# The feed-forward chain out of the first stage of a fused transformer layer, and 21 pieces of row maxima ahead of slot 0 in place of 26

## The chip, the core and the metric

The kernel runs on one core of a Trainium2 chip. The metric is the device time of one execution in microseconds, lower is better. TensorE (PE) does the matrix products, VectorE (DVE), ScalarE (ACT) and GpSimd (POOL) work beside it, and SyncE (SP) issues all DMAs. The engines run their own instruction streams and meet only at semaphores.

## The reference

Two layers over x, 2048 tokens of width 128, 16 heads of width 64:

```
xn = layernorm(x)
x  = x + attn0(xn) + ffn0(xn)            # first layer
   attn0: q = rope(xn Wq), latent = xn Wd (64 wide), k = rope(latent Wku), v = latent Wvu
          softmax(q k^T / 8, causal) v, then Wo
   ffn0:  z = second normalisation of xn * gamma + beta
          w_q = clip(round(W / (mean|W| + eps)), -1, 1);  g = max|z|
          y = clip(z * 128 / g) @ w_q * (g * mean|W| / 128)
x  = x + attn1(layernorm(x)) + ffn1(...)  # second layer: small products and three cycles of a gelu network
```

Two numbers in it are maxima over everything: g = max|z|, which ffn0 needs before its product, and the largest entry of the products Wvu Wo, which the kernel uses to scale them for float16.

## The kernel before, in words

Nearly all time is attn0. The 16 heads are 8 pairs. Each head is 20 **units** (a chunk of 512 queries against two blocks of 128 keys), and a unit has a **slot** of the loop: 320 slots, 40 for a pair. Each engine walks the same list of slots by hand-written code and does its share.

In slot w, PE (`slot`) does the scores of unit w+3 (`LAG`) in two halves (L569, L570, and L573 on the diagonal), the values of unit w (24 short products, L587 to L591), and the works of the slot. **Works** use a ring of four PSUM banks (`WK`): pieces of the row maxima of a later head (`max_piece` L547, read by DVE at L971 or L975), the rotations of the next pair's queries and keys (`rope`, L535 to L540, DVE L1017 to L1025, ACT `high`, POOL `low`), the maxima turned into a row (`mrow`, L556, DVE L985, then a DMA by SP into QM), and the output product of a finished pair (`turn` and `outs`). Before PE fills a bank it waits until the bank's last reader is done. ACT takes the exponential (L1235), POOL the low part of the probabilities (L1389). `works_of_slot` says which works a slot has: a `first` list ahead of the scores' first half, a `second` list between the two halves.

**Row maxima.** The scores of a head are shifted by their row maxima, computed ahead as 40 pieces a head (`PIECES`). 26 pieces (`AHEAD * PER_SLOT`) stand before slot 0, then two in each slot.

**The first stage** is what stands before slot 0 (`PROLOGUE`): layernorm and its transposes, the scales of the weights (am_ready, `maxima(0, 3)`, L862 to L876), the 16 rotations of pair 0, then the 26 pieces. The first three units' scores stand after pieces 21, 22 and 23 (`SCORES_AFTER`). Woven into it is the feed-forward chain: the transposes of z (L511, `ffn_transposes`, after rope 13), their copies on ACT (L1292, `ffn_copy`), the products Wvu Wo (L499), the maximum of z (L917), of the products (L920), spreading both over the partitions (L449, L454, L457), the scales (L929 to L944), POOL's scaling and clipping of z (L1378, L1380), four products of z with the weights (L521, after pieces 16, 17, 18 and 20), added to x into ACC by DVE (L957), and three small products for the second layer (`coupling`, L487, L491, after pieces 22, 23 and 24).

SP is one queue. After the last rotation of pair 0 it issues, in the order of its code, the second half of the keys of head 0 (L374), KL (L391), the two halves of `stack(0, 1, ...)` for head 1 (12 DMAs each, L352 to L362), and only then the rows of head 0's maxima, `mrow(0, 0)` and `mrow(0, 1)` (L367). The first scores wait for `mrow(0, 0)`:

```
                        if a == SCORES_AFTER:
                            pe.sem_inc(unit_summed, PBUF)
                            pe.wait_ge(first_low, 64)
                            pe.wait_ge(kl_ready, 1)
...
                            if k0 == 0:
                                pe.wait_ge(mrow_stacked[c % 2], 16)
```

Of the kernel before, what the change touches and what calls it, by code (L numbers as in the profile page):

```python
# [67 lines left out]
ROPE_SLOTS = (0, 3, 9, 13, 15, 19, 21, 23)  # L68
ROPE_PARTS = ((0, 0), (0, 1), (1, 0), (1, 1), (0, 2), (0, 3), (1, 2), (1, 3))
# [4 lines left out]

def rope_of_slot(w, lag):

    ahead, at = divmod(w - lag, SLOTS)
    if w < lag or at not in ROPE_SLOTS or ahead + 1 >= PAIRS:
        return None
    return ROPE_SLOTS.index(at), ahead + 1  # L80


def pieces_of_slot(w):

    return [divmod((w + AHEAD) * PER_SLOT + j, MAXES) for j in range(PER_SLOT) if (w + AHEAD) * PER_SLOT < H * MAXES]


def works_of_slot(w):

    first, second = [], []  # L90
    for e, p in pieces_of_slot(w - 1):
        if p in CHUNK_MAXED:
            second.append(("mrow", CHUNK_MAXED[p], e))
    for (e, p), place in zip(pieces_of_slot(w), (first, second)):
# [5 lines left out]
    for lag, kind in ((TURN_LAG, "turn"), (OUT_LAG, "out")):  # L100
        e, u = divmod(w - lag, UNITS)
        if 0 <= e < H and e % 2 and u in CHUNK_END:
            first.append((kind, CHUNK_END[u], e))
    return first, second
# [3 lines left out]
for _p in range(AHEAD * PER_SLOT):  # L108
    PROLOGUE += [("max", _p)] + ([("mrow", CHUNK_MAXED[_p])] if _p in CHUNK_MAXED else [])
# [9 lines left out]
RING = [0] + [1 + (len(PROLOGUE) + j) % FIRST_WORK_BANKS for j in range(FIRST_WORK_BANKS)]  # L119
BANKS = [1 + n % FIRST_WORK_BANKS if n < len(PROLOGUE) else RING[(n - len(PROLOGUE)) % WORK_BANKS]  # L120
         for *_, n in ALL_WORKS]
FFN_AFTER = (16, 17, 18, 20)
SCORES_AFTER = 21
COUPLING_AFTER = (22, 23, 24)


def build(nc, x, wqT, wkT, wv, woT, mats, cols, rows, cosT, sinT, out):
    with ExitStack() as ctx:
# [59 lines left out]
        AMX = sb("AMX", [P, 2])  # L188
        DG = sb("DG", [3, 2, 3])
# [39 lines left out]
        XM = (OU, WK[:, 0, :])  # L229
        FFN_BANKS = (OU, RS, OU, RS)  # L230
# [20 lines left out]
        am_turned, dg_ready, am_spread = sem("am_turned"), sem("dg_ready"), sem("am_spread")  # L251
        rd_ready, var2_ready, std2_ready = sem("rd_ready"), sem("var2_ready"), sem("std2_ready")
# [60 lines left out]
        def bank_read(kind, a, e):  # L313
# [8 lines left out]
            return (turn_low, chunk(e // 2, a) + 1) if kind == "turn" else (acc_ready, NCH + chunk(e // 2, a) + 1)  # L322
# [111 lines left out]
        def _(pe):  # L434
# [11 lines left out]
            def turn_maxima(k, n):  # L446

                pe.wait_ge(am_ready, k + 1)
                pe.transpose(XM[k][0:n, 0:P], AM[:, 3 * k:3 * k + n], mat(IDENT)).then_inc(am_turned, 1)  # L449

            def spread_maxima(k, n):

                pe.wait_ge(dg_ready, k + 1)
                mm = pe.matmul(XM[k][:, P:P + n], ONES[0:n, :], DG[0:n, k, 0:n], start=True, stop=True,  # L454
                               skip_group_check=True)
                if k:
                    mm = pe.matmul(XM[k][:, P + n:P + n + 1], ONES[:, :], AM[:, 5:6], start=True, stop=True,  # L457
                                   skip_group_check=True)
                mm.then_inc(am_spread, 1)

            turn_maxima(0, 3)
            spread_maxima(0, 3)
# [18 lines left out]
            def coupling(k):  # L481

                if k == 0:
                    pe.wait_ge(rest_in, 48)
                    pe.wait_ge(gg_used, 2)
                    pe.wait_ge(acc_ready, NCH)
                    pe.matmul(RS[:, 0:D], mat(V1), mat(Q1), start=True, stop=True).then_inc(m1_ready, 1)  # L487
                else:
                    pe.wait_ge(m1_copied, k)
                    lhs, rhs = ((M1[:, 0, :], mat(WO1T)), (mat(Q1T), M1[:, 1, :]))[k - 1]  # L490
                    pe.matmul(RS[:, 0:D], lhs, rhs, start=True, stop=True).then_inc(m1_ready, 1)  # L491

            def latent_to_model():

                pe.wait_ge(g_in, 32)
                pe.wait_ge(lats_used, 2)
                for h in range(H):
                    q0, n = h % 2 * L, h // 2
                    mm = pe.matmul(GG_BANKS[n // 4][q0:q0 + L, n % 4 * D:(n % 4 + 1) * D], WV[:, h, :], WO[:, h, :],  # L499
                                   start=True, stop=True, skip_group_check=True)  # L500
                    if h % 8 == 7:
                        mm.then_inc(gg_ready, 1)

            def ffn_transposes():
                pe.wait_ge(z_scaled, NT)
                pe.wait_ge(latt_used, NCH)
                for c in range(NCH):
                    if c == NCH - 1:
                        pe.wait_ge(zt_copied, 1)
                    for t in range(4):  # L510
                        mm = pe.transpose(ZT_BANKS[c][:, t * P:(t + 1) * P], Z[:, 4 * c + t, :], mat(IDENT))  # L511
                    mm.then_inc(zt_ready, 1)

            def ffn(c):
                pe.wait_ge(wf_ready, 1)
                pe.wait_ge(gg_used, 2)
# [86 lines left out]
            def outs(c, n, pair_):  # L603

                at = slice(pair_ * D, (pair_ + 1) * D)
                pe.wait_ge(turn_low, chunk(pair_, c) + 1)
                for t in range(4):
# [70 lines left out]
            def work(kind, a, e, n):  # L678
# [38 lines left out]
            for n, (kind, a) in enumerate(PROLOGUE):  # L717
# [3 lines left out]
                if kind == "rope":  # L721
# [9 lines left out]
                    if not kind_ and a % 2:  # L731
                        latent(c)
                    if a == 2 * ROPES - 5:
                        latent_by_token()
                    if a == 2 * ROPES - 3:
                        ffn_transposes()
                    if a == 2 * ROPES - 1:
                        latent_to_model()
                elif kind == "max":
# [5 lines left out]
                    if a == 0:  # L745
                        turn_maxima(1, 2)
                    if a == 1:
                        spread_maxima(1, 2)
                    if a in COUPLING_AFTER:
                        coupling(COUPLING_AFTER.index(a))  # L750
                    if a in FFN_AFTER:
                        ffn(FFN_AFTER.index(a))
                    if a == SCORES_AFTER:
                        pe.sem_inc(unit_summed, PBUF)
# [11 lines left out]
            pe.wait_ge(m1_copied, 3)  # L766
# [4 lines left out]
            pe.wait_ge(acc_ready, PAIRS * NCH + NCH)  # L771
# [35 lines left out]
        def _(v):  # L807
# [51 lines left out]
            v.wait_ge(std2_ready, 1)  # L859
            v.reciprocal(RD2[:, :], SD[:, :]).then_inc(rd2_ready, 1)  # L860
# [3 lines left out]
            v.tensor_reduce(AM[:, 2:3], WKU[:, :], AX.X, ALU.max, apply_absolute_value=True).then_inc(am_ready, 1)  # L864

            def maxima(k, n):

                v.wait_ge(am_turned, k + 1)
                link(v.tensor_reduce(AMX[0:n, k:k + 1], XM[k][0:n, 0:P], AX.X, ALU.max))
# [8 lines left out]
            maxima(0, 3)  # L878
            split(1)
# [26 lines left out]
            def coupling(k):  # L906

                v.wait_ge(m1_ready, k + 1)
                if k == 0:
                    v.tensor_tensor(M1[:, 0, :], RS[:, 0:D], mat(BLK), ALU.mult).then_inc(m1_copied, 1)  # L910
                else:
                    v.tensor_copy(M1[:, 2 - k, :], RS[:, 0:D]).then_inc(m1_copied, 1)

            def other_maxima():

                v.wait_ge(zt_copied, NCH)
                v.tensor_reduce(AM[:, 3:4], ZT[:, :], AX.X, ALU.max, apply_absolute_value=True)  # L917
                for q in range(2):
                    v.wait_ge(gg_ready, q + 1)
                    last = v.tensor_reduce(AMX[:, q:q + 1], GG_BANKS[q], AX.X, ALU.max, apply_absolute_value=True)  # L920
                link(last)
                v.tensor_reduce(AM[:, 4:5], AMX[:, 0:2], AX.X, ALU.max)
                v.wait_ge(rest_in, 48)
                v.tensor_reduce(AM[:, 5:6], mat(W_FFN), AX.X, ALU.add, apply_absolute_value=True).then_inc(am_ready, 1)

            def scales():

                v.wait_ge(am_spread, 2)
                link(v.tensor_scalar(AMG[:, 3:6], XM[1][:, P:P + 3], 1e-30, None, ALU.max))  # L929
                link(powers_of_two(4, 5))  # L930
                link(v.tensor_scalar(SC[:, 6:7], IV[:, 4:5], 1.0, None, ALU.mult))
                v.reciprocal(SC[:, 2:3], AMG[:, 3:4]).then_inc(gg_scale, 1)
                v.wait_ge(gg_scale, 1)
                v.tensor_scalar(SC[:, 2:3], SC[:, 2:3], QB, None, ALU.mult).then_inc(z_scale, 1)
                v.tensor_scalar(SC[:, 7:8], EX[:, 1:2], EX[:, 4:5], None, ALU.mult)
# [535 lines left out]
```

## Time and profile before

| | |
|---|---|
| median of 3 runs | 830.23 us (827.59 to 831.59) |
| the profiled execution's own time | 829.89 us |
| its span | 828.1 us, so 1.8 us lie around the span |
| mean granted TensorE clock | 0.967 of 2.4 GHz |
| busy | PE 92%, POOL 80%, DVE 80%, ACT 59% |
| PE over 99 to 180 us | 80.52 of 81.00 us busy |
| slot 0 on PE | from 94.63 us |

A row of the trace gives the start in the span, the duration, the engine, the line and what is written from what. What stands in brackets behind it is how long the engine was idle before it, and whose result ended that. Neighbouring instructions of one line are merged ("x4").

### The profile page before, as it was taken

The page shows a single profiled execution, that of the slowest core. Times are in us where ns is not written, and L with a number is a line of the kernel's source. Part 1 is how long each engine was busy: PE and PEld are TensorE (multiplying, and loading weights), DVE is VectorE, ACT ScalarE, POOL GpSimd, SP SyncE. Part 2 cuts the span into 40 slices and gives each one's busy share as a digit, 9 for nine tenths or more (in the row PEclk, how much of TensorE's full clock was granted, in tenths as well). Part 3 has the DMA queues.
Part 4 walks back from the last instruction along what each step waited for, and adds up shares of the span by engine and source line. Part 5 has one row for each costly group of instructions (what it writes and reads, how often), then busy time and mean ns, then how long its engine had stood idle before and what let it go on. Part 6 is the DMA issues. An engine that isn't in the chain of part 4 may idle for free.

```text
span 828.1 us, 24642 instructions
## 1 busy us (share of the span) xinstructions
PE 763.4 (92%) x9952; PEld 507.0 (61%) x9952; DVE 660.6 (80%) x1599; ACT 486.4 (59%) x847; POOL 662.2 (80%) x715
## 2 busy tenths in 40 slices
PE   2746799999999999999999999999999999999668
PEld 1323466676666666766676667666776667677335
DVE  6865588878887889788978898889888988774674
ACT  7540366666666666566666666566656565667533
POOL 1744499989999899989998989898989998999000
PEclk9965799999999999999999999999999999999979
DMA  9331001121102110220113011301130112100223
GB/s 260 96 83 38 1 3 40 27 53 40 36 20 58 47 25 17 53 66 11 31 42 76 3 40 41 78 3 40 40 75 6 40 38 56 28 3 2 51 61 93
DMA packets 28354, 37.72 MB, mean 46 GB/s; under 512 B 8400, under 2 KB 13648, under 8 KB 28240
## 3 DMA queue, kind: packets, MB, share of 16 engines
q1 hardware_dynamic: 28240, 36.14, 17.4%
q8 instruction: 79, 1.29, 0.7%
q14 instruction: 35, 0.29, 0.1%
HBM read 6.69 MB, written 1.05 MB: 9 GB/s over the span
## 4 chain that ended last, share of the span: by engine, by line
PE 70%; DVE 18%; issue 5%; ACT 5%; POOL 2%; DMA 0%; ACTq 0%; DVEq 0%
PE ST L569 12%; PE ST L570 11%; PE WK L547 11%; PE OO L589 6%; PE OO L587 6%; PE OO L591 6%; DVE MP L975 4%; DVE WK L1017 2%; DVE XN L1020 2%; DVE WK L971 2%; DVE XN L1025 2%; PE WK L599 1%; PE ST L573 1%; PE WK L535 1%; PE WK L536 1%
## 5 line engine op out<-in xcount | busy, mean ns | idle before, releaser
L1389 POOL TENSOR_TENSOR PL<-PR 128x512 f16<-128x512 f32 (+3 forms) x640 | 564.0, 913 | 72.0 <-ACT PR L1235 68.6
L1235 ACT ACTIVATE PR<-ST,SC 128x512 f32<-128x512 f32 (+3 forms) x640 | 377.3, 621 | 222.7 <-PE ST L570 130.0
L975 DVE TENSOR_REDUCE MP<-WK 128x1 f32<-128x512 f32 x384 | 260.5, 685 | 75.7 <-PE WK L547 74.0
L587 PE MATMUL OO<-LS,PR 128*128 128x65 f16 x2176 | 230.9, 192 | 0.5 <-POOL PL L1389 0.2
L589 PE MATMUL OO<-LS,PR 128*128 128x64 f16 x2176 | 230.4, 193 | 0.0
L591 PE MATMUL OO<-LS,PL 128*128 128x65 f16 x2176 | 229.8, 192 | 0.0
L547 PE MATMUL WK<-KK,QS 128*128 128x512 f16 (+3 forms) x640 | 225.0, 354 | 2.7 <-DVE MP L975 1.7
L569 PE MATMUL ST<-QS,KK 128*128 128x512 f16 (+3 forms) x640 | 222.7, 348 | 2.2 <-ACT PR L1235 0.3
L570 PE MATMUL ST<-QM,KL 65*128 65x512 f16 (+3 forms) x640 | 223.7, 350 | 0.0
L587 PEld LDWEIGHTS OO<-LS,PR 128*128 128x128 bf16 x2176 | 201.8, 97 | 28.1 <-POOL PL L1389 0.9
L589 PEld LDWEIGHTS OO<-LS,PR 128*128 128x128 bf16 x2176 | 200.2, 97 | 23.2 <-issue 0.3
L591 PEld LDWEIGHTS OO<-LS,PL 128*128 128x128 f16 x2176 | 199.9, 98 | 0.0
L971 DVE CUSTOM_DVE_ANT_0 WK<-WK,WM 128x128 f32<-128x128 f32 (+3 forms) x256 | 124.7, 492 | 16.2 <-PE WK L547 15.3
L570 PEld LDWEIGHTS ST<-QM,KL 65*128 65x128 f16 x640 | 62.3, 97 | 47.3 <-issue 0.8
L569 PEld LDWEIGHTS ST<-QS,KK 128*128 128x128 f16 x640 | 62.1, 97 | 41.1 <-ACT PR L1235 14.6
L547 PEld LDWEIGHTS WK<-KK,QS 128*128 128x128 f16 x640 | 63.0, 99 | 34.9 <-DVE MP L975 4.2
L1364 POOL TENSOR_TENSOR SG<-XN,SG 128x512 f16<-128x512 f32 x56 | 64.9, 1159 | 0.0
L1226 ACT ACTIVATE SG<-XN 128x512 f16<-128x512 f32 x56 | 35.3, 630 | 44.5 <-DVE XN L1020 44.5
L573 PE MATMUL ST<-MK,IDB 128*128 128x128 bf16 x256 | 56.0, 219 | 0.0
L1017 DVE TENSOR_TENSOR WK<-WK,SIN 128x512 f32<-128x512 f32 x64 | 45.2, 706 | 0.9 <-PE WK L537 0.6
L1020 DVE TENSOR_TENSOR XN<-WK,XN 128x512 f32<-128x512 f32 x56 | 38.7, 691 | 1.9
L1025 DVE TENSOR_TENSOR XN<-WK,COS 128x512 f32<-128x512 f32 x56 | 38.0, 679 | 1.2 <-PE WK L537 0.9
(241 smaller groups left out, 823.1 us busy)
## 6 DMA issues: line engine op xcount, KB each, us to landing
KK<-SG SPq DMA_DIRECT2D x128, 64.0 KB, 2.0
QS<-SG SPq DMA_DIRECT2D x120, 64.0 KB, 2.0
QM<-SG SPq DMA_DIRECT2D x60, 64.0 KB, 2.0
KL<-SG SPq DMA_DIRECT2D x60, 64.0 KB, 2.0
SG<-COS SPq DMA_DIRECT2D x16, 128.0 KB, 2.3
X<-x SPq DMA_DIRECT2D x4, 256.0 KB, 3.8
COS<-cosT SPq DMA_DIRECT2D x2, 512.0 KB, 10.5
SIN<-sinT SPq DMA_DIRECT2D x2, 512.0 KB, 12.9
```

The lines of the kernel that those rows point to most:

```text
L547: pe.matmul(bank, QS[:, slot, t * P:(t + 1) * P], KK[:, slot, k:k + w], start=True, stop=True).then_inc(max_ready, 1)
L569: pe.matmul(ST[:, n, n0:CH], KK[:, slot, k * P:(k + 1) * P], QS[:, slot, q], start=True, stop=False)
L570: mm = pe.matmul(ST[:, n, n0:CH], KL[:, slot, k * P:(k + 1) * P], QM[:, slot, q], start=False, stop=not diagonal)
L573: mm = pe.matmul(ST[:, n, n0:n0 + P], IDB[:, :], MK[:, :], start=False, stop=True)
L587: pe.matmul(o, PH[:, b, j, ts], LS[:, k0 + j, 0:L + 1], start=(k0 + j + t == 0), stop=False, skip_group_check=True)
L589: pe.matmul(o[:, 0:L], PH[:, b, j, ts], LS[:, k0 + j, LOW:LOW + L], start=False, stop=False, skip_group_check=True)
L591: mm = pe.matmul(o, PL[:, b, j, ts], LS[:, k0 + j, 0:L + 1], start=False, stop=(k0 + j == 4 * c + t), skip_group_check=True)
L971: v.tensor_tensor_reduce(out=WK[:, bank_of(n), 0:w], in0=WK[:, bank_of(n), 0:w], in1=WM[:, CH - w:CH], scale=1.0, scalar=NEG, op0=ALU.add, ...
L975: v.tensor_reduce(best, WK[:, bank_of(n), 0:w], AX.X, ALU.max).then_inc(piece_done, 1)
L1235: act.activation(PR[:, g % PBUF, j, n0:CH], ST[:, scores_bank(g, j), n0:CH], ACT.Exp, scale=SC[:, 0:1]).then_inc(probs_ready, 1)
L1364: pool.tensor_tensor(SG[:, part + 1, cs], rb[:, k % RB_BUFS, :], SG[:, part, cs], ALU.subtract)\
L1389: pool.tensor_tensor(PL[:, b, j, n0:CH], PR[:, b, j, n0:CH], PH[:, b, j, n0:CH], ALU.subtract)\
```

## The change

The chain leaves the first stage in pieces. The transposes of z stand between the rotations 9, 10, 11 and 13, one chunk at a time. The products Wvu Wo stand after pieces 2 and 5 and are copied out of PSUM as float32 (`G32`, in XN). Everything that follows goes into slots: the maximum of the products at slots 24 and 25, spread at 26 and 28, their high and low parts at 30 to 32; the maximum of z at 64 to 70, spread at 72 and 76, its scaling on ACT and clipping on DVE at 104 to 111, the four products at 150 to 158 and the coupling at 190 to 196. The first add into ACC is now head 1's output, with x as its other input, at slots 34 to 37. ACC is free until then and serves as the buffer of pair 1's rotations, which move to slots 5 to 22. 21 pieces stand before slot 0 and slots 0 to 4 have three each, so from slot 5 on the pieces are where they were. The scores stand after pieces 16, 17 and 18. On DVE, the maxima of the weights no longer stand behind the reciprocal of the second normalisation, and on ACT the first half of z stands after the first latent copy. SP's list is the same, instruction for instruction.

```diff
+FIRST_ROPE_SLOTS = (5, 8, 10, 12, 15, 17, 20, 22)
+FIRST_PIECES, EARLY_PER_SLOT = 21, 3
+MODEL_AFTER = (2, 5)
+ZT_AFTER = (9, 10, 11, 13)
+FIRST_TURNS = ((32, 34), (33, 35), (35, 37))
+GG_MAX_AT, GG_HIGH_AT, GG_LOW_AT = (24, 25), 30, (31, 32)
+Z_MAX_AT, Z_SCALE_AT, Z_CLIP_AT = (64, 66, 68, 70), (104, 106, 108, 110), (105, 107, 109, 111)
+EXTRA = {26: ("peak", 0), 28: ("spread", 0), 72: ("peak", 1), 76: ("spread", 1),
+         150: ("ffn", 0), 152: ("ffn", 1), 156: ("ffn", 2), 158: ("ffn", 3),
+         190: ("net", 0), 192: ("net", 1), 196: ("net", 2)}
...
-FFN_AFTER = (16, 17, 18, 20)
-SCORES_AFTER = 21
-COUPLING_AFTER = (22, 23, 24)
+SCORES_AFTER = FIRST_PIECES - 5
...
             split(0)
-            v.wait_ge(std2_ready, 1)
-            v.reciprocal(RD2[:, :], SD[:, :]).then_inc(rd2_ready, 1)
             v.wait_ge(w_in[0], 16)
             v.tensor_reduce(AM[:, 0:1], WQ[:, :], AX.X, ALU.max, apply_absolute_value=True)
             v.wait_ge(w_in[1], 32)
             v.tensor_reduce(AM[:, 2:3], WKU[:, :], AX.X, ALU.max, apply_absolute_value=True).then_inc(am_ready, 1)
...
+            split(1)
+            v.wait_ge(std2_ready, 1)
+            v.reciprocal(RD2[:, :], SD[:, :]).then_inc(rd2_ready, 1)
...
+            def ffn(c, n):
                 pe.wait_ge(wf_ready, 1)
-                pe.wait_ge(gg_used, 2)
-                pe.wait_ge(z_ready, 1)
-                if c >= 2:
-                    pe.wait_ge(acc_ready, c - 1)
+                pe.wait_ge(z_ready, c + 1)
                 for t in range(4):
-                    mm = pe.matmul(FFN_BANKS[c][:, t * P:(t + 1) * P],
+                    mm = pe.matmul(WK[:, bank_of(n), t * P:(t + 1) * P],
...
                     if a == SCORES_AFTER:
+                        pe.wait_ge(gg_copied, 2)
+                        pe.wait_ge(zt_copied, NCH)
+                        pe.wait_ge(lats_used, 2)
...
-            pe.wait_ge(m1_copied, 3)
...
+                if w == GG_HIGH_AT:
+                    act.wait_ge(gg_scale, 1)
+                    for q in range(2):
+                        at = slice(q * CH, (q + 1) * CH)
+                        act.activation(GGH[:, at], G32[:, at], ACT.Copy, scale=SC[:, 6:7]).then_inc(gg_high, 1)
...
             for k in range(2 * NCH):
                 if k < NCH:
                     latent_high(k)
+                if k == 0:
+                    ffn_normalised(0, Z_BEFORE)
                 high(*divmod(k, NCH), k, 0, RB0)
-                if k == 0:
+                if k == 1:
                     ffn_normalised(Z_BEFORE, NT)
-                if k == 5:
-                    latent_copies()
+                if k == 4:
                     act.wait_ge(rest_in, 48)
-                if k == 6:
                     ffn_copy(0)
                     ffn_copy(1)
+                if k == 5:
                     ffn_copy(2)
-            ffn_copy(3)
+                    latent_copies()
+                if k == 6:
+                    ffn_copy(3)
...
-            pool.wait_ge(wf_ready, 1)
-            pool.wait_ge(z_scale, 1)
-            pool.tensor_scalar(ZT[:, :], ZT[:, :], SC[:, 2:3], QB - EPS, ALU.mult, ALU.min).then_inc(z_clipped, 1)
```

What stands on PE before, between pieces 15 and 22 of the row maxima (L547): the four products of z with the weights (L521), and only behind the last of them the scores of the first unit (L569 to L573).

```order
L521 MATMUL OO<-WT,XNT 128x128 x4
L547 MATMUL WK<-KK,QS 128x256
L521 MATMUL OO<-WT,XNT 128x128 x4
L547 MATMUL WK<-KK,QS 128x512
L521 MATMUL OO<-WT,XNT 128x128 x4
L547 MATMUL WK<-KK,QS 128x512
L547 MATMUL WK<-KK,QS 128x384
L521 MATMUL OO<-WT,XNT 128x128 x4
L547 MATMUL WK<-KK,QS 128x512
L569 MATMUL ST<-QS,KK 128x512
L570 MATMUL ST<-QM,KL 128x512
L573 MATMUL ST<-MK,IDB 128x128
```

What stands there on PE in the changed kernel (pieces are L577, mrow L586, scores L599 to L603), from the last pieces of chunk 1 on:

```order
L577 MATMUL WK<-KK,QS 128x512 x2
L586 MATMUL WK<-MA,NM 4x128
L577 MATMUL WK<-KK,QS 128x512 x2
L577 MATMUL WK<-KK,QS 128x128
L577 MATMUL WK<-KK,QS 128x512 x2
L599 MATMUL ST<-QS,KK 128x512
L600 MATMUL ST<-QM,KL 128x512
L603 MATMUL ST<-MK,IDB 128x128
```

Nothing of the feed-forward part is left between the pieces and the scores. The four products went to the loop: on PE in slot 150 one of them (L551, WK from the weights WT and z) now stands between a piece and the second half of a unit's scores, ahead of the values.

```order
L599 MATMUL ST<-QS,KK 128x512
L600 MATMUL ST<-QM,KL 128x512
L577 MATMUL WK<-KK,QS 128x256
L551 MATMUL WK<-WT,XNT 128x128 x4
L599 MATMUL ST<-QS,KK 128x512
L600 MATMUL ST<-QM,KL 128x512
L617 MATMUL OO<-LS,PR 128x65
```

In the rotations of pair 0's keys (L539, L540 before), PE had the transposes of z (L511) as one block:

```order
L539 MATMUL WK<-LT,WKH 128x512
L540 MATMUL WK<-LT,WKL 128x512
L511 MATMUL ST<-MA,XN 128x128 x8
L511 MATMUL WK<-MA,XN 128x128 x4
L511 MATMUL ST<-MA,XN 128x128 x4
L539 MATMUL WK<-LT,WKH 128x512
L540 MATMUL WK<-LT,WKL 128x512
```

Now the rotations are L569 and L570 and the transposes L544, a chunk after each of three rotations; only the fourth waits for a copy on ACT, and that is the copy of the first.

```order
L544 MATMUL ST<-MA,XN 128x128 x4
L569 MATMUL WK<-LT,WKH 128x512
L570 MATMUL WK<-LT,WKL 128x512
L544 MATMUL ST<-MA,XN 128x128 x4
L569 MATMUL WK<-LT,WKH 128x512
L570 MATMUL WK<-LT,WKL 128x512
L544 MATMUL WK<-MA,XN 128x128 x4
```

## Rows read from the trace of the kernel before

**Rows 1.** Busy us by stage: PE, PEld, DVE, ACT, POOL, granted clock, DMA.
```profile
84.00:94.50 10.50, 5.84 (x28) 2.76 (x26) 5.06 (x12) 3.16 (x6) 4.83 (x6) 0.83 0.01 2
94.50:99.00 4.50, 4.37 (x31) 2.17 (x32) 1.81 (x5) 1.32 (x2) 1.04 (x1) 0.55 0.00 0
99.00:180.00 81.00, 80.52 (x1144) 54.56 (x1141) 68.71 (x162) 50.49 (x88) 75.38 (x84) 1.00 0.10 24
```

**Rows 2.** All waits of PE from 98 to 745 us.
```profile
PE ST L569 <- ACT PR L1235: 0.3, 1, 0.3
```

**Rows 3.** Chain that ended last, in order of time: start, us, engine, line.
```profile
59.22 7.17 POOL XNT L1378
...
94.63 0.61 PE WK L547
...
442.32 0.61 ACT OTH L1252
...
528.18 0.61 ACT OTH L1252
```

**Rows 4.** Scales of the weights, in order of time.
```profile
4.50 0.95 SPq L333 DMA_DIRECT2D PR<-wkT  x1
...
17.23 1.74 DVE L864 TENSOR_REDUCE AM<-PR 128x1 f32<-128x1536 f32 x1
...
19.43 0.28 DVE L869 TENSOR_REDUCE AMX<-OO 3x1 f32<-3x128 f32 x1 [0.47 <-PE OO L449]
```

**Rows 5.** DMA issues: count, size of one, us from issue to landing.
```profile
PR<-wkT SPq DMA_DIRECT2D x1, 384.0 KB, 11.4
...
KK<-SG SPq DMA_DIRECT2D x4, 64.0 KB, 2.0
```

**Rows 6.** The last rotations of pair 0, in order of time.
```profile
41.24 0.58 ACT L1286 ACTIVATE LS<-OO 128x512 f16<-128x512 f16 x1
...
41.91 0.69 DVE L1020 TENSOR_TENSOR ACC<-WK,ACC 128x512 f32<-128x512 f32 x1
...
43.67 1.47 ACT L1292 ACTIVATE XNT<-ST,CO 128x512 f32<-128x512 f32 x2
44.52 0.72 PEld L511 LDWEIGHTS ST<-MA,XN 128*128 128x128 f32 x4 [2.85 <-ACT XNT L1292]
...
46.53 0.69 DVE L1025 TENSOR_TENSOR ACC<-WK,COS 128x512 f32<-128x512 f32 x1 [3.93 <-PE WK L540]
...
48.84 0.63 ACT L1226 ACTIVATE SG<-ACC 128x512 f16<-128x512 f32 x1 [3.03 <-DVE ACC L1020]
```

**Rows 7.** SP's queue after the last rotation.
```profile
49.49 2.41 SPq L374 DMA_DIRECT2D KK<-SG  x4
...
53.21 0.59 SPq L352 DMA_DIRECT2D QS<-SG  x1
...
68.41 23.76 SPq L367 DMA_DIRECT2D QM<-MT  x3
```

**Rows 8.** From the first scores into slot 1, in order of time.
```profile
83.75 0.15 PEld L569 LDWEIGHTS ST<-QS,KK 128*128 128x128 f16 x1
...
85.33 1.16 ACT L1235 ACTIVATE PR<-ST,SC 128x512 f32<-128x512 f32 x2 [25.36 <-PE ST L573]
...
98.98 0.38 PE L547 MATMUL WK<-KK,QS 128*128 128x512 f16 x1
...
99.19 0.38 PE L569 MATMUL ST<-QS,KK 128*128 128x512 f16 x1
```

**Rows 9.** DVE's last scales, and eight float32 products 128x128 near the end.
```profile
57.19 0.15 DVE L934 TENSOR_SCALAR SC<-SC 128x1 f32<-128x1 f32 x1
...
59.04 0.21 DVE L944 TENSOR_SCALAR SC<-AMG,SC 128x1 f32<-128x1 f32 x1
...
822.11 1.95 PE L658 MATMUL WK<-MA,PL 128*128 128x128 f32 x16
```

**Rows 10.** POOL's costliest shape, 100 to 700 us: count, busy, mean ns.
```profile
L1389 POOL TENSOR_TENSOR PL<-PR 128x512 f16<-128x512 f32 x393 | 397.9, 1041 | 39.4 <-ACT PR L1235 36.4
```

More of the change, by code:

```diff
@@ L72 @@
 CHUNK_PIECE = {min(p for p, (t, _, _) in enumerate(PIECES) if t // 4 == c): c for c in range(NCH)}
+MODEL_AFTER = (2, 5)
[6 more added lines that the diff above has]
+         190: ("net", 0), 192: ("net", 1), 196: ("net", 2)}
+FFN_PAIR = 3
 def rope_of_slot(w, lag):
     ahead, at = divmod(w - lag, SLOTS)
-    if w < lag or at not in ROPE_SLOTS or ahead + 1 >= PAIRS:
+    places = ROPE_SLOTS if ahead else FIRST_ROPE_SLOTS
+    if w < lag or at not in places or ahead + 1 >= PAIRS:
         return None
-    return ROPE_SLOTS.index(at), ahead + 1
+    return places.index(at), ahead + 1
 def pieces_of_slot(w):
-    return [divmod((w + AHEAD) * PER_SLOT + j, MAXES) for j in range(PER_SLOT) if (w + AHEAD) * PER_SLOT < H * MAXES]
+    if w < 0:
+        return []
+    done = [min(FIRST_PIECES + EARLY_PER_SLOT * v, (v + AHEAD) * PER_SLOT, H * MAXES) for v in (w, w + 1)]
+    return [divmod(p, MAXES) for p in range(*done)]
 def works_of_slot(w):
@@ L93, in works_of_slot @@
             second.append(("mrow", CHUNK_MAXED[p], e))
-    for (e, p), place in zip(pieces_of_slot(w), (first, second)):
+    for (e, p), place in zip(pieces_of_slot(w), (first, second, second)):
         place.append(("max", p, e))
@@ L99, in works_of_slot @@
             second.append(("rope", 2 * k + swapped, 2 * pair))
-    for lag, kind in ((TURN_LAG, "turn"), (OUT_LAG, "out")):
+    for n, (lag, kind) in enumerate(((TURN_LAG, "turn"), (OUT_LAG, "out"))):
         e, u = divmod(w - lag, UNITS)
-        if 0 <= e < H and e % 2 and u in CHUNK_END:
+        if 0 <= e < H and e % 2 and u in CHUNK_END and (e > 1 or CHUNK_END[u] == NCH - 1):
             first.append((kind, CHUNK_END[u], e))
+        for c in range(NCH - 1):
+            if FIRST_TURNS[c][n] == w:
+                first.append((kind, c, 1))
+    if w in EXTRA:
+        second.append((*EXTRA[w], 0))
     return first, second
 PROLOGUE = [("rope", r) for r in range(2 * ROPES)]
-for _p in range(AHEAD * PER_SLOT):
+for _p in range(FIRST_PIECES):
     PROLOGUE += [("max", _p)] + ([("mrow", CHUNK_MAXED[_p])] if _p in CHUNK_MAXED else [])
@@ L321, in bank_read @@
                 return mt_copied, chunk(e, a) + 1
-            return (turn_low, chunk(e // 2, a) + 1) if kind == "turn" else (acc_ready, NCH + chunk(e // 2, a) + 1)
+            if kind == "peak":
+                return dg_ready, a + 2
+            if kind == "spread":
+                return (gg_scale, 1) if a == 0 else (z_scale, 1)
+            if kind == "ffn":
+                return ffn_added, a + 1
+            if kind == "net":
+                return m1_copied, a + 1
+            return (turn_low, chunk(e // 2, a) + 1) if kind == "turn" else (acc_ready, chunk(e // 2, a) + 1)
         @block.sync
@@ L493, in latent_to_model @@
-            def latent_to_model():
+                lhs, rhs = ((mat(V1), mat(Q1)), (M1[:, 0, :], mat(WO1T)), (mat(Q1T), M1[:, 1, :]))[k]
+                pe.matmul(WK[:, bank_of(n), 0:D], lhs, rhs, start=True, stop=True).then_inc(m1_ready, 1)
+            def latent_to_model(half):
                 pe.wait_ge(g_in, 32)
-                pe.wait_ge(lats_used, 2)
-                for h in range(H):
+                pe.wait_ge(lats_used, half + 1)
+                for h in range(8 * half, 8 * half + 8):
@@ L498, in latent_to_model @@
                     q0, n = h % 2 * L, h // 2
-                    mm = pe.matmul(GG_BANKS[n // 4][q0:q0 + L, n % 4 * D:(n % 4 + 1) * D], WV[:, h, :], WO[:, h, :],
+                    mm = pe.matmul(GG_BANKS[half][q0:q0 + L, n % 4 * D:(n % 4 + 1) * D], WV[:, h, :], WO[:, h, :],
                                    start=True, stop=True, skip_group_check=True)
[L501 to L512, printed above, removed]
@@ L514, in ffn, with ffn_transposes @@
-            def ffn(c):
+                mm.then_inc(gg_ready, 1)
+            def ffn_transposes(c):
+                pe.wait_ge(z_scaled, 4 * c + 4)
+                pe.wait_ge(latt_used, min(c + 1, NCH - 1))
+                if c == NCH - 1:
+                    pe.wait_ge(zt_copied, 1)
+                for t in range(4):
+                    mm = pe.transpose(ZT_BANKS[c][:, t * P:(t + 1) * P], Z[:, 4 * c + t, :], mat(IDENT))
+                mm.then_inc(zt_ready, 1)
+            def ffn(c, n):
@@ L606, in outs @@
                 pe.wait_ge(turn_low, chunk(pair_, c) + 1)
+                if not pair_:
+                    pe.wait_ge(gg_used, 2)
                 for t in range(4):
@@ L691, in work @@
                     turn(a, n, e)
+                elif kind == "peak":
+                    peak(a, n)
+                elif kind == "spread":
+                    spread(a, n)
+                elif kind == "ffn":
+                    ffn(a, n)
+                elif kind == "net":
+                    net(a, n)
                 else:
@@ L876, in powers_of_two @@
                 return v.reciprocal(IV[:, a:b], EX[:, a:b])
-            maxima(0, 3)
-            split(1)
+            maxima(0, 3, OU)
             v.wait_ge(am_spread, 1)
@@ L914, in other_maxima @@
[L914 to L924, printed above, removed]
@@ L1045, in works @@
                         add_out(a, n, chunk(e // 2, a) + 1)
+                    elif kind == "peak":
+                        maxima(a + 1, 1, WK[:, bank_of(n), :])
+                    elif kind == "spread":
+                        (gg_scales, z_scales)[a](n)
+                    elif kind == "ffn":
+                        add_ffn(a, n)
+                    elif kind == "net":
+                        coupling(a, n)
             def stats(c):
-                v.wait_ge(acc_ready, (PAIRS - 1) * NCH + c + 1 + NCH)
+                v.wait_ge(acc_ready, (PAIRS - 1) * NCH + c + 1)
                 for t in range(4 * c, 4 * c + 4):
@@ L1081, in slot @@
                 works(second)
+                for at, step in ((GG_MAX_AT, gg_max), (GG_LOW_AT, gg_low), (Z_MAX_AT, z_max), (Z_CLIP_AT, z_clip)):
+                    if w in at:
+                        step(at.index(w))
                 if w == TOTAL - 1:
```

195 lines of the change are left out of this document (109 added, 86 removed).

## The prediction

> **What bounds the kernel now.** I read the busy time by stage first. From 99 us on PE is busy 80.52 of 81.00 us at the full clock, POOL 75.38 and DVE 68.71 [rows 1]. The list of PE's waits has one entry of 0.3 us for the whole loop [rows 2], so the loop is PE's: 40 slots take 528.18 - 442.32 = 85.86 us, 2.15 us each [rows 3], and what PE is given more there costs its own length, what it is given less comes back. Ahead of slot 0 it is otherwise. PE is busy 5.84 of the 10.50 us from 84 us on [rows 1], and the chain of the last end runs there through POOL's scaling of z (7.17 us from 59.22) and DVE before it comes to the piece with which slot 0 starts, at 94.63 us [rows 3]. So the question is when slot 0 starts, and what the loop is given to carry.
>
> **The front.** The maxima of the weights need the second half of wkT. It is issued at 4.50 [rows 4] and lands 11.4 us later [rows 5], at 15.9; the maximum over it takes 1.74 us. Before, it started at 17.23 [rows 4]; now it starts on the landing and ends at 17.6 in place of 19.0. Behind it DVE now has a split (0.69, the size of DVE's row in [rows 6]) and a small reciprocal (estimated 0.25), so the next step, at 19.43 before [rows 4], starts at about 18.5: 0.9 us earlier, not 1.3. Bounds 0 and 1.3.
>
> **The rotations.** DVE stood idle for 3.93 us ahead of the next to last pair of rotations' works, since PE sat in the block of z's transposes, whose last four waited 2.85 us for ACT's copy [rows 6]. With the transposes spread out, the one that waits needs the copy of chunk 0, which ACT makes right after the fourth rotation's high part. The idle goes, and DVE is done 0.9 + 3.9 = 4.8 us earlier. What is late next is ACT: from 41.24 - 0.9 = 40.3 it has one copy of z (0.74, half of the 1.47 for two), four latent copies (0.58 each with overlap, 2.0 together), a high part (0.6) and the last copy of z (0.7) ahead of the last high part [rows 6]. That is 44.4, against 48.84 before: 4.4 us earlier. Bounds: 0.9, if ACT's added copies eat it all, and 4.8.
>
> **SP decides the first scores.** The last high part lets SP issue 4 DMAs of keys (49.49), 2 of KL, then from 53.21 the 24 of head 1, and only then, at 68.41, the row of maxima that the first scores need [rows 7]. That is 19 us of issuing without a gap, 0.63 us for each. Before, it was hidden: the scores came at 83.75 [rows 8], behind POOL and the products. Without the chain it lies open. The row goes out at 68.41 - 4.4 = 64.0. No row shows how long a row of 1 KB takes to land; the nearest is 2.0 us for 64 KB [rows 5], and I take it, with bounds 1.0 and 3.0. First scores at **66.0**. The pieces are not in the way: 17 of them at no more than 0.7 us, begun about 46, with two turns of maxima into rows at about 1 us, are done by 59. So PE should stand idle for some 7 us there. If SP issued head 1's DMAs behind the row this gap would go, but its list is unchanged.
>
> **From the first scores to slot 0.** Before, 94.63 - 83.75 = 10.9 us, with the last product's add and the three coupling products in between. Now only three units of scores and four pieces are left. The first exponential starts 1.6 us after the first weights, two take 1.16 us [rows 8]. Each further half waits for the exponential two halves back; at half the clock a product of 512 columns costs 0.43 us, twice the 0.21 between the starts at 98.98 and 99.19 [rows 8]. Units 1 and 2 end at about 5.0 us and two pieces follow: **5.8 us**, bounds 4.5 and 8. Slot 0 starts at 71.8 in place of 94.63: **-22.8 us**.
>
> **What the loop carries more, on PE.** 16 float32 products of 128x128 (slots 150 to 158): eight of them take 1.95 us with the last one's tail [rows 9], so some 0.22 each, 3.6 us. Three more of the coupling, 0.7. Five pieces of 512 columns, 1.1. One row of maxima, two transposes and three tiny products for the spreads, an estimated 0.3 together, bounds 0.2 and 1.0. Sum **+5.7 us**. Slots 0 to 4 have three pieces for DVE as well, at most 2.1 us a slot of 2.15, and no rotations, so I cost them nothing beyond PE's part. Slot 0 itself ran at 0.55 of the clock and took 98.98 - 94.63 = 4.35 us [rows 1, 8]; after its pause PE will start low again, so this comes back unchanged and cancels.
>
> **What it carries more, on DVE, ACT and POOL.** DVE gets some 16 operations of 128x512 at 0.7 us, two sets of scales (that of z some 2.1 us, as from 57.19 to 59.25 [rows 9], the other about 1) and small ones: 16 us over 170 slots, and 3.4 us for the pieces. DVE idles 12.3 us in 81 [rows 1], 0.33 us a slot, more where no rotations stand, and all of these are there. PE only waits once DVE is about four works behind, some 2.5 us. The scales of z at slot 76 come close to that, and three products of slot 26, 28 and 72 wait on DVE's work of the slot before. I take **+1.0 us** for all stalls; below it is 0, and from above 19, if DVE's added time were all exposed. ACT's two high parts at slot 30 (1.2 us) lie in its idle time, 30 us in 81 [rows 1].
>
> One rule speaks against hiding this. POOL's subtraction of 128x512 takes 1041 ns on the mean, so a slot of full blocks costs POOL 2.08 of 2.15 us [rows 10], and the new low parts of the products read two SBUF operands where they read PSUM before. The Trainium skill (SBUF — State Buffer, "Who interferes with whom") has such a DVE instruction, and one in a two-port mode, hold POOL's reads off for its whole length. By that rule the two low parts and four clips would cost POOL up to 4 us in two places, and the sum would rise by as much, to 818, if none of it fell in POOL's own idle time. POOL has 5.6 us of that in 81 [rows 1] and is two units ahead of PE, so my sum leaves it out.
>
> **Sum.** The profiled execution took 829.9 us, 0.3 below the median of the runs. 829.9 - 22.8 + 5.7 + 1.0 = 813.8; in terms of the median **814**.
>
> **Rivals.**
> - *The rotations don't gain.* ACT's copies and the high parts get into each other's way and SP starts only 0.9 us earlier. For it: ACT has 4.0 us of copies between the last three high parts. Against: it idled 3.03 us before the last [rows 6]. Price 3.5 us: 817.5.
> - *DVE backs up in the loop.* The added scales and maxima leave it four works behind beside the turns, and PE stands in 6 to 12 us. For it: DVE is 85% busy. Against: rows 2, not a wait on DVE in 647 us, rotations included. 819 to 825.
> - *More is saved.* Landing in 1 us, slot 0 after 4.5 us, no stalls, the small products free: 814 - 1.0 - 1.3 - 1.0 - 0.7 = 810, and at 1.2 us more from the clock rising early in slot 0, 809.
> - *Slower: the clock stays low.* PE comes out of a pause of 7 us at 66 us and, with the exponentials setting its pace, is granted half the clock through the first slots. Slot 0 shows the price, 4.35 us against 2.15 [rows 3, 8]. Each more slot at half the clock costs 2.1 us, so the change is worth nothing from about 8 slots (16.1 / 2.1) and slower by over 0.5% from 10: 834 and more. Against: before, PE had stages as loose (0.83 from 84 us) and one slot brought the clock back [rows 1]. The Trainium skill (TensorE: Matmul & The Clock Gate, "HAM oscillation — how this bites in real kernels") describes kernels that fall back again and again because each wait is long; by that rule the pause costs only its own restart, since behind it no wait is long.
> - *It doesn't do what it says.* A wait left in the first stage on a chain now in the loop would hang, not cost; what remains (copies of the products and of z ahead of the scores) is done by 56 us.
>
> **How the numbers follow.** Forecast (809.5 to 818) 0.63; rotations don't gain, or POOL held off (to 820) 0.12; DVE backs up (to 826) 0.11; more saved (below 809.5) 0.09; no change 0.03; slower 0.02. The likeliest is 814. What this measurement can tell from no change is about 0.5%, 4.2 us, so all but the last two are faster: 0.95. The range 807 to 822 leaves out half of "more saved", half of "DVE backs up", and the last two, 0.15.
>
> **What would show it.** DVE without the idle of 3.9 us ahead of the last rotations; the last high part at 44 to 45; SP's first row of maxima at 64; PE idle for some 7 us until 66, waiting for that DMA, clock low; slot 0 at 72; from there on PE at 99% and 5.7 us more in the loop, with next to no waits. Wrong if slot 0 starts later than 77 or PE's waits in the loop sum to over 4 us.

## The result, and the profile after

The changed kernel takes **815.39 us** at the median of 4 runs (813.25 to 818.18), the kernel before 829.8 (827.59 to 831.59): a ratio of 0.9844, 95% interval 0.9812 to 0.9876. Forecast were 814 and faster. The profiled execution took 814.05 us with a span of 812.3.

The stages ahead of the loop, busy us of PE, PEld, DVE, ACT and POOL, then granted clock and DMA, against [rows 1]:

```profile
50.00:57.00 7.00, 4.92 (x12) 1.00 (x10) 6.07 (x18) 1.71 (x3) 0.00 (x0) 0.50 0.42 105
57.00:64.30 7.30, 0.03 (x1) 0.02 (x1) 0.77 (x2) 0.00 (x0) 0.00 (x0) 0.50 0.36 91
64.30:69.60 5.30, 5.29 (x20) 2.22 (x21) 1.18 (x3) 2.75 (x6) 2.76 (x5) 0.55 0.00 0
```

DVE's last maxima end at 57.8 us; from there to 64.3 nothing runs but SP and the DMA engines. The same place in order of time (start, us, engine, line; in brackets the idle before and what ended it), which answers to [rows 6, 7, 8]:

```profile
42.23 0.81 ACT L1368 ACTIVATE XNT<-ST,CO 128x512 f32<-128x512 f32 x1
42.90 0.66 ACT L1291 ACTIVATE SG<-ACC 128x512 f16<-128x512 f32 x1
...
47.30 0.59 SPq L389 DMA_DIRECT2D QS<-SG  x1
...
62.50 11.79 SPq L404 DMA_DIRECT2D QM<-MT  x3
64.28 0.10 PEld L599 LDWEIGHTS ST<-QS,KK 128*128 128x128 f16 x1 [7.75 <-issue]
64.31 0.58 PE L599 MATMUL ST<-QS,KK 128*128 128x512 f16 x1 [7.28 <-DMA QM<-MT]
...
69.24 0.76 PE L577 MATMUL WK<-KK,QS 128*128 128x512 f16 x3
...
71.78 0.38 PE L577 MATMUL WK<-KK,QS 128*128 128x512 f16 x1
```

The last high part of the rotations (L1291) stands at 42.90, right behind a copy of z and without idle, where it had waited 3.03 us for DVE [rows 6]. SP issues head 1's 24 DMAs from 47.30 and then, at 62.50, the row of maxima. PE waits 7.28 us for exactly that DMA. The first scores come at 64.3. The three merged pieces at 69.24 are pieces 19, 20 and 21, and 21 belongs to slot 0: slot 0 begins at about 69.6 and slot 1 at 71.78, against 94.63 and 98.98 [rows 3, 8].

What the loop then costs more is read from one mark a pair, the row "ACT OTH" on the chain that ended last: the last chunk's `turn` of each pair. After:

```profile
162.25 0.61 ACT OTH L1318
249.55 0.61 ACT OTH L1318
336.19 0.61 ACT OTH L1318
425.62 0.61 ACT OTH L1318
512.15 0.61 ACT OTH L1318
598.02 0.61 ACT OTH L1318
```

And before, beside the two in [rows 3]:

```profile
184.78 0.61 ACT OTH L1252
270.62 0.61 ACT OTH L1252
356.48 0.61 ACT OTH L1252
...
614.03 0.61 ACT OTH L1252
```

| stretch | before | after | more | what is new in it |
|---|---|---|---|---|
| slot 1 to mark 1 | 85.80 | 90.47 | 4.67 | pieces, a row of maxima, the moved rotation, the products' maximum, their scale, high and low parts, later turns |
| mark 1 to 2 | 85.84 | 87.30 | 1.46 | maximum and scale of z |
| mark 2 to 3 | 85.86 | 86.64 | 0.78 | scaling of z on ACT, clips on DVE |
| mark 3 to 4 | 85.84 | 89.43 | 3.59 | four products of z |
| mark 4 to 5 | 85.86 | 86.53 | 0.67 | coupling |
| mark 5 to 6 | 85.85 | 85.87 | 0.02 | nothing |
| mark 6 to the end | 214.07 | 214.28 | 0.21 | nothing |

Slot 1 is 27.2 us earlier, 11.4 us are given back, the span is 15.8 us shorter. Of the 11.4, 0.65 are not new work: three products of a rotation stood in slot 0 before and stand behind slot 1 now. Of the five pieces, 0.4 us lie in slot 0 and 0.7 in the first stretch of the table.

### The profile page after: what moved, and what is told of

The parts are those of the page before. It is cut to its first block, busy times and chain, and to the rows that moved or that the text cites. A ratio compares the mean times of both kernels' runs of the same rounds, so it can differ in the third digit from the quotient of the medians.

```text
span 812.3 us, 24674 instructions
## 1 busy us (share of the span) xinstructions
PE 758.1 (93%) x9955; PEld 503.4 (62%) x9955; DVE 661.5 (81%) x1611; ACT 491.6 (61%) x853; POOL 651.5 (80%) x713
## 4 chain that ended last, share of the span: by engine, by line
PE 68%; DVE 19%; issue 5%; ACT 4%; SPq 3%; DMA 2%; ACTq 0%; DVEq 0%
PE ST L599 12%; PE ST L600 11%; PE WK L577 10%; PE OO L619 6%; PE OO L617 6%; PE OO L621 6%; DVE MP L1029 5%; DVE WK L1078 2%; DVE WK L1025 2%; DVE XN L1081 2%; DVE XN L1086 1%; PE ST L603 1%; DMA PR<-wkT 1%; PE WK L565 1%; PE WK L567 1%
## 5 line engine op out<-in xcount | busy, mean ns | idle before, releaser
L599 PE MATMUL ST<-QS,KK 128*128 128x512 f16 (+3 forms) x640 | 223.0, 348 | 9.8 <-DMA QM<-MT 7.3
L577 PE MATMUL WK<-KK,QS 128*128 128x512 f16 (+3 forms) x640 | 222.3, 351 | 4.6 <-DMA KK<-SG 4.0
L1025 DVE CUSTOM_DVE_ANT_0 WK<-WK,WM 128x128 f32<-128x128 f32 (+3 forms) x256 | 124.7, 492 | 22.2 <-PE WK L577 21.4
L599 PEld LDWEIGHTS ST<-QS,KK 128*128 128x128 f16 x640 | 62.1, 97 | 49.7 <-ACT PR L1300 15.4
L577 PEld LDWEIGHTS WK<-KK,QS 128*128 128x128 f16 x640 | 62.4, 98 | 36.9 <-issue 5.6
L603 PE MATMUL ST<-MK,IDB 128*128 128x128 bf16 x256 | 56.5, 221 | 0.0
L1444 POOL TENSOR_TENSOR SG<-XN,SG 128x512 f16<-128x512 f32 x48 | 55.7, 1160 | 0.0
L1291 ACT ACTIVATE SG<-XN 128x512 f16<-128x512 f32 x48 | 30.3, 631 | 38.6 <-DVE XN L1081 38.6
L1025 DVE DVE_READ_ACCUMULATOR2_ANT MP<- 128x1 f32 x256 | 35.7, 140 | 0.1
L1081 DVE TENSOR_TENSOR XN<-WK,XN 128x512 f32<-128x512 f32 x48 | 33.2, 692 | 1.6
```

Of the source, the lines that this page charges most:

```text
L577: pe.matmul(bank, QS[:, slot, t * P:(t + 1) * P], KK[:, slot, k:k + w], start=True, stop=True).then_inc(max_ready, 1)
L599: pe.matmul(ST[:, n, n0:CH], KK[:, slot, k * P:(k + 1) * P], QS[:, slot, q], start=True, stop=False)
L603: mm = pe.matmul(ST[:, n, n0:n0 + P], IDB[:, :], MK[:, :], start=False, stop=True)
L1025: v.tensor_tensor_reduce(out=WK[:, bank_of(n), 0:w], in0=WK[:, bank_of(n), 0:w], in1=WM[:, CH - w:CH], scale=1.0, scalar=NEG, op0=ALU.add, ...
```

## The experiments

The changed kernel was run once more as the measure of three others.

> The changed kernel once more, as the measure for the three that run beside it. Both theories: 814 to 816 us, first scores at about 64 us, waiting for the DMA of the first row of maxima.

Measured: 815.92 us (813.1 to 818.26), ratio to before 0.9837, interval 0.9813 to 0.986. First scores at 65.06, 5.63 us of waiting for the DMA of the row.

**SP's rows early.** Two lines change their place:

```diff
             stack(0, 1, 0)
-            stack(0, 1, 1)
             mrow(0, 0)
             mrow(0, 1)
+            stack(0, 1, 1)
             mrow(0, 2)
```

> The changed kernel, with SP's two rows of maxima issued between the two halves of head 1's stack instead of behind both. Theory (SP's queue decides the first scores): the row goes out at about 55 in place of 62.5 us and lands 1.8 us later, PE comes to the scores from its 17 pieces at 57, so they start at 57 in place of 64.3 and the kernel is 7 us faster, 807 to 808. Rival (the idle of PE at 57 to 64 is only cover, and head 1's keys, now 1.3 us later, or POOL and ACT in the first slots are the next bound): 1 to 2 us faster at most.

Measured: 808.81 us (808.29 to 809.22), ratio 0.9753, interval 0.9733 to 0.9773, wholly below that of the changed kernel: 7.1 us faster. In its trace the row goes out at 55.16, and PE goes from its pieces into the scores without a wait, at 58.49 us where 57 were expected:

```profile
56.07 1.16 PE L577 MATMUL WK<-KK,QS 128*128 128x512 f16 x3
57.49 1.21 PE L577 MATMUL WK<-KK,QS 128*128 128x512 f16 x2 [0.25 <-DVE MP L1029]
58.49 0.63 PE L599 MATMUL ST<-QS,KK 128*128 128x512 f16 x1
```

The second half of head 1's list starts at 57.27 in place of 54.90 us, since SP now also waits for the second row, and it holds nothing up: from the first scores to mark 1 it is 97.06 us, against 98.06 in the changed kernel. The theory stands, the rival falls. What comes last before the scores is now PE's own list of pieces. Run again beside another kernel:

> The changed kernel with SP's rows of maxima early, once more, as the measure for the next: 808 to 809.5 us, the second half of wkT landing at 14.6 to 16.6 us, first scores at 58 to 60.

Measured: 806.67 us (805.26 to 811.18), ratio 0.9735, interval 0.9707 to 0.9764. First scores at 58.90.

**The same edit in the kernel before.**

> The kernel before with the same edit of SP's list: the two rows of maxima between the halves of head 1's stack. Theory (there the feed-forward chain decides and SP's queue is hidden behind it): no change, 829 to 831 us, slot 0 at 94 to 95 us. Rival (SP's queue costs in any case): up to 7 us faster.

Measured: 827.88 us against 827.23, ratio 1.0005, interval 0.9981 to 1.003. No change, though its row went out at 60.35 in place of 68.41. SP's queue costs something only once the chain is gone. The verdict rests on the medians of 10 and 13 runs, not on the two traces: the profiled execution was the slowest of its ten (831.85), and slot 0 stands at 96.60 in it, where 94 to 95 were expected. PE had 0.50 of the clock from 84 to 94 us there, against 0.84 in the trace before.

**26 pieces ahead of slot 0 again.**

```diff
-FIRST_PIECES, EARLY_PER_SLOT = 21, 3
+FIRST_PIECES, EARLY_PER_SLOT = 26, 3
```

> The changed kernel with 26 pieces ahead of slot 0 again, two in every slot, scores behind piece 21. Theory (SP's queue decides): the five pieces fall into PE's idle time ahead of the scores, which stay at about 64.3 us, and the loop carries five products of 0.21 us less: 1 us faster than the changed kernel, so 21 for 26 gained nothing. Rival (the pieces decide when the scores start): first scores 3 us later, 2 us slower.

Measured: 814.57 us (814.2 to 815.97), ratio 0.9825, interval 0.9805 to 0.9846. That overlaps the changed kernel's, so the time alone tells only that nothing is lost. The trace tells the rest: the first scores still wait for the row (4.86 us, at 63.45), and from them to mark 1 it is 96.15 us (159.60 - 63.45) in place of 98.06 in the changed kernel run beside it (163.12 - 65.06). Fewer pieces ahead of slot 0 gained nothing here and put 1.9 us into the loop, where 1 us was expected: the pieces (1.1) and the turn of a row of maxima with its wait (0.65).

> Both edits: SP's rows early and 26 pieces ahead. Theory: with the row out of the way the pieces on DVE are the bound, 5 of 0.62 us, so the scores come at about 60 and this is 3 us slower at slot 0 and 1 us better in the loop: 2 us slower than rows early alone, 809 to 810. Rival (PE has room in either case): the same as rows early alone, or 1 us faster.

Measured: 808.66 us (806.52 to 811.56), ratio 0.9749, interval 0.9725 to 0.9773: the same as rows early alone, where 2 us more were expected. Its trace has the expected parts. From the last high part to the first scores it is 17.4 us (45.21 to 62.62) in place of 15.3 (43.15 to 58.49), and from there to mark 1 95.87 in place of 97.06. That would make 0.9 us, which these runs cannot tell.

**The transposes as one block.** On PE all four behind rope 13, on ACT the latent copies first and then the copies of z, as before:

```diff
-                    if a in ZT_AFTER:
-                        ffn_transposes(ZT_AFTER.index(a))
...
+                    if a == 2 * ROPES - 3:
+                        for z in range(NCH):
+                            ffn_transposes(z)
```

> The changed kernel with the transposes of z and their copies as one block again, on PE behind rope 13 and on ACT behind the latent copies, as before. Theory (SP starts when the last rotation's high part is done): DVE's idle of 3.9 us is back, the last high part at 46 to 47 in place of 42.9 us, the first scores at 67.5 to 68, the kernel 3.5 to 4 us slower, about 818.5. Rival (the idle of PE ahead of the scores covers it): no change.

Measured: 819.19 us (817.92 to 820.69), ratio 0.991, interval 0.9885 to 0.9934, slower than both runs of the changed kernel. DVE's idle is back, and the last high part stands at 47.29:

```profile
40.29 0.69 DVE L1082 TENSOR_TENSOR ACC<-WK,ACC 128x512 f32<-128x512 f32 x1
44.98 0.69 DVE L1087 TENSOR_TENSOR ACC<-WK,COS 128x512 f32<-128x512 f32 x1 [4.00 <-PE WK L570]
```

The first scores came at 68.69. The 8.48 us that PE idles ahead of them cover nothing, since SP's queue starts with the last high part.

**DVE's front undone.** The reciprocal ahead of the maxima again, the split behind:

> The changed kernel with only DVE's front undone: the reciprocal of the second normalisation ahead of the maxima of the weights, a split behind them. Theory: the scales of the weights come at about 21.2 us in place of 19.2, everything up to the first scores moves by 2 us, first scores at 66.3. Rival (wkT's landing decides in both): less than 0.5 us.

818.13 us, a single run. The reciprocal of the scales, which ends the chain, stands at 20.61 us; in the changed kernel it stood at 19.02 and 19.52. The last high part is at 44.72, the first scores at 66.16, 1.1 to 1.9 us later. Both expectations missed: here it is less than 2 us and more than 0.5.

What the new order gives depends on when wkT lands. In the traces with the new order the reciprocal stands at 18.62 where the maximum over wkT began at 14.64 (rows early), but at 20.58 and 20.63 where it began at 16.61 and 16.66 (rows early again, and rows early with 26 pieces). Against 20.61, the last two gained next to nothing.

**The weights' DMAs first.** On top of rows early:

```diff
                 sp.dma_start(WKU[half * L:half * L + L, :], wkT).then_inc(w_in[1], 16)
+            sp.wait_ge(w_in[0], 16)
+            sp.wait_ge(w_in[1], 32)
```

> Rows early, and SP waits until wqT and wkT have landed before it issues the tables and everything behind them. Theory (in the changed kernel the front hangs on wkT, which shares the DMA engines with the loads issued behind it): wkT lands at 12 to 13 in place of about 15 us, DVE's two maxima run back to back from 12 to 15.6, and all that follows comes 1 to 2 us earlier, 807 us, with less spread between runs. Rival (the tables, delayed, are now the last to land ahead of the first rotation, or wkT was not slowed by them): no change or 1 to 3 us slower.

Measured: 808.69 us (805.86 to 810.17), ratio 0.9759, interval 0.973 to 0.9788. It overlaps rows early beside it, so no gain is shown. In its trace the maximum over wkT begins at 14.40 us, on the landing, where 12 to 13 were expected:

```profile
14.40 1.75 DVE L898 TENSOR_REDUCE AM<-PR 128x1 f32<-128x1536 f32 x1 [0.28 <-DMA PR<-wkT]
```

against, in rows early run again:

```profile
16.61 1.75 DVE L896 TENSOR_REDUCE AM<-PR 128x1 f32<-128x1536 f32 x1 [2.20 <-DMA PR<-wkT]
```

The first scores came 2.0 us earlier (56.85), the span was 1.6 us shorter, and the median of five was 2 us longer. Without the wait the maximum also began at 14.64 (rows early) and 14.76 us (26 pieces), so the two traces do not show that the wait brought the landing forward. Whether this order is worth anything stays open.

**Without the clips.** DVE only counts the semaphore up; the clipping of z is left out.

> The changed kernel without DVE's four clips of z at slots 105 to 111; the clipping is left out. Theory (the 0.8 us that the third pair's 40 slots took more, 86.64 in place of 85.86, though PE has no more work there, is DVE's lateness from the clips, which take 0.86 us at the median beside POOL): the third pair is back at 85.9 to 86.1. Rival (it is ACT's four scalings): stays at 86.6.

813.37 us, a single run. The stretch from mark 2 to mark 3, busy us of PE, PEld, DVE, ACT, POOL:

```profile
248.82:334.69 85.87, 85.59 (x1201) 58.04 (x1200) 73.46 (x175) 55.92 (x97) 78.95 (x89) 1.00 0.16 39
```

With the clips:

```profile
249.55:336.19 86.64, 85.93 (x1201) 58.08 (x1200) 75.66 (x179) 56.02 (x96) 79.56 (x89) 1.00 0.15 39
```

All 0.77 us are gone, with ACT's scalings still there. It was the clips, and of the four it was the first: laid beside the trace without clips, PE loses 0.25 us at the turn at 306.69, which waits for DVE's normalised output, and 0.53 at the turn of the maxima into a row at 308.15, both behind the clip at 305.0. Behind the other three it loses nothing.

**A constant in every run that waits for the row.** From the start of the last high part to the first scores:

| kernel | last high part | first scores | between |
|---|---|---|---|
| changed | 42.90 | 64.31 | 21.41 |
| changed, again | 43.63 | 65.06 | 21.43 |
| 26 pieces | 42.04 | 63.45 | 21.41 |
| block of transposes | 47.29 | 68.69 | 21.40 |
| front undone | 44.72 | 66.16 | 21.44 |
| no clips | 42.30 | 63.72 | 21.42 |
| rows early | 43.15 | 58.49 | 15.34 |
| rows early, again | 43.71 | 58.90 | 15.19 |
| weights first | 41.84 | 56.85 | 15.01 |
| rows early, 26 pieces | 45.21 | 62.62 | 17.41 |

Whatever changes ahead of it or in the pieces, the 21.4 us stay: they are SP's list, 30 DMAs and one landing. Where the row is moved up, in the last four lines, they shrink at once.

## Why the prediction was right, and where its terms were not

**The bound that opens.** Right. SP's queue decides the first scores: a wait of 7.28 us for the DMA (about 7 were forecast), 7.1 us gained by moving two lines, none by the same edit in the kernel before.

**The front: 0.9 us forecast, 2.0 measured.** The chain ends at 19.02 in place of 21.04, mostly since wkT landed at 15.0 and not at the 15.9 worked out from the trace before. The step took a landing from one execution for a constant. Over eight traces with DVE's new order and SP's loads issued alike, the maximum over wkT began between 14.64 and 16.66 us and the scales came at 18.62 to 20.63: a gain of 0.4 to 2.4 us, wider than the stated bounds of 0 and 1.3.

**The rotations: last high part at 44.4 forecast, 42.90 measured.** 1.1 of the 1.5 us is the front. ACT as the next one late was right: the part stands without idle behind the copy of z.

**SP to the first scores: 21.6 us forecast, 21.4 measured.** The row landed 1.8 us after its issue; 2.0 was taken from 64 KB.

**First scores to slot 0: 5.8 us forecast, 5.3 measured.** Slot 0 at 69.6 in place of 71.8.

**The clock of slot 0 cancels: wrong.** PE was granted 0.55 from 64.3 to 69.6 us and 1.00 behind, having worked through its scores nearly without idle (5.29 of 5.30 us). So slot 0 took 2.16 us in place of 4.35 [rows 8]. Slot 0 before also held three products of a rotation, 0.65 us at the full clock, which now come later; in their place it has 0.4 us more of pieces. At the full clock slot 0 before would have taken some 2.4 us, so some 1.9 us is the clock.

**The loop: 6.7 us forecast, 11.4 measured from slot 1.** Without the 0.65 of the rotation that only moved, and with the 0.4 of pieces in slot 0, it is 11.1. The four products were sized right (3.6, measured 3.59), so was the coupling (0.7, 0.67), and the five pieces (1.1). Two terms were not.
- *The small works on PE*, estimated at 0.3 us with bounds of 0.2 and 1.0. Spreading the scale of z over the partitions was 4 matmul instructions of one column each:

```profile
239.14 0.38 PE L577 MATMUL WK<-KK,QS 128*128 128x512 f16 x1
239.44 0.38 PE L498 MATMUL WK<-DG,ONES 1*128 1x1 f32 x2
239.75 0.38 PE L501 MATMUL WK<-AM,ONES 128*128 128x1 f32 x2
240.00 0.22 PE L599 MATMUL ST<-QS,KK 128*128 128x128 f16 x1
```

  A piece that starts at 239.14 would let the next product start at 239.36; it starts at 240.00. That is 0.64 us for four columns, as much as three products of 512. The other spread took 0.40, the turn of a maximum at slot 26 0.36 with its wait, the row of maxima in slot 1 0.65 with its wait. Together these are 2.1 us, and with the second turn 2.2, where the upper bound was 1.0.
- *The stalls*, estimated at 1.0 us. With the works above taken off, 3.6 us are left for them. The clips took 0.77 of it. PE's waits from 75 to 740 us are no longer one:

```profile
PE WK L586 <- DVE NM L1034: 1.3, 4, 0.3
PE ST L599 <- ACT PR L1300: 0.6, 2, 0.4
PE WK L641 <- DVE OTL L1053: 0.2, 1, 0.2
```

  The turn of the maxima into a row (`mrow`) waited for DVE at 144.03, 220.57 and 308.15, and at 73.03, ahead of this list, for another 0.38 us. The fourth in the list, at 732.64, is not new; the kernel before has it at 748.63. I had asked when PE would run out of PSUM banks, four works behind; `mrow` waits for DVE's last piece itself and meets its lateness at once. PE idled 1.95 of the 92.65 us from slot 0 to mark 1, against 0.48 of 90.15 before. Of that stretch's 4.7 us, the pieces are 0.7, the moved rotation 0.65 and the row, the turn and the spread above 1.4. Of the other 1.9, 1.0 is the rest of PE's added idle: waits for the exponential at 115.76 and 126.83 (0.37 and 0.23), for the maxima at 144.03 (0.32) and for the low part of head 1's output at 145.97 (0.25), less what PE idled before. Some 0.9 us are put down to nothing, and no run took them apart.

**The rule on SBUF** was left out of the sum as a cost to POOL. The trace shows a cost to both sides. The four clips, the two low parts, and POOL's subtractions around the low parts (139 to 146 us) and around the clips (304 to 319 us):

```profile
L1008 DVE TENSOR_SCALAR XNT<-XNT x4: 409/862/971, 305.0 to 317.0; 128x512 f32<-128x512 f32 x4
...
L975 DVE SCALAR_TENSOR_TENSOR GGL<-XN,SC,GGH x2: 919/1117/1315, 140.0 to 143.8; 128x512 bf16<-128x512 f32 x2
...
L1463 POOL TENSOR_TENSOR PL<-PR x7: 1037/1040/1489, 138.7 to 145.6; 128x512 f16<-128x512 f32 x7
...
L1463 POOL TENSOR_TENSOR PL<-PR x15: 396/1039/1227, 303.7 to 318.6; 128x512 f16<-128x512 f32 x12, 128x384 f16<-128x384 f32 x1, 128x256 f16<-128x256 f32 x1, 128x128 f16<-128x128 f32 x1
```

(shortest, median and longest in ns). The clip of 409 ns began at 313.19, while POOL stood idle; the three of 767 to 971 began with a subtraction of POOL under way. The low parts took 1.1 us at the mean, where before, reading PSUM, two took 1.41 together. But POOL lost time as well: the subtractions that followed the low parts took 1484 and 1489 ns, those that followed the three slow clips 1217 to 1227, where none of the 561 in the trace before took more than 1049 and none without the clips, from 302 to 317 us, more than 1041. POOL's part sums to some 1.5 us. The list of PE's waits above has none for POOL; what PE lost to the clips, 0.77 us behind the first, it lost to DVE's lateness. The Trainium skill (SBUF — State Buffer, "Who interferes with whom") says of a DVE instruction in a two-port mode and one of GpSimd that whichever issues first has the shared ports for its whole instruction while the other blocks. The rows agree with that in both directions, DVE held by the subtraction under way and the next subtraction held by DVE; no run here took POOL away to show the first.

**The sum.** Slot 0 was 2.2 us earlier than forecast, its clock gave 1.9, and the loop cost 4.4 more than forecast (11.1 in place of 6.7). The sum's 813.8 and the profiled 814.05 meet because the errors have opposite signs, not because each term was right: that the number was hit so closely is luck. The median of the runs is 815.39, against a forecast of 814. Of the rivals, "more is saved" came in part (landing, slot 0, clock) and so did "DVE backs up" (PE waited for DVE, but in `mrow` and for single results, and not four works behind); "the clock stays low" not at all: it rose before slot 0.

## What to carry to other kernels

When a chain leaves a critical stage, look for the queue that it covered: one in-order DMA queue with 24 transfers for later ahead of the one that is needed now was worth 7 us, found by adding up its issue times, and closed by moving two lines (806.7 to 808.8 us, against 815.4 to 815.9). Work spread into the loop of a saturated engine costs its length; what costs more than its length are tiny operations and every place where that engine waits on another's latest result instead of on a buffer.

## What was not expected of the hardware

Four float32 matmul instructions of one column each took PE 0.64 us at the full clock, against 0.22 for one product of 512 float16 columns. A clip of 128x512 between SBUF tiles took DVE 409 ns when it began with POOL idle and 767 to 971 with a subtraction of POOL under way, and POOL's next subtraction then took 1217 to 1227 ns in place of 1041: both engines lost. And the same load, issued in the same order, landed up to 2.0 us apart from execution to execution (the maximum over wkT began at 14.64 to 16.66 us), which moves everything behind once the front waits for it.
